# Low-rank second factors of two expert tiles, split into two 64-row groups of the array

### Which function is being tuned?

```python
def _fused_linear(x, W, qa, qb, scale, w):
    out = x @ W.T
    a = jnp.einsum('th,krh->tkr', x, qa)
    b = jnp.einsum('tkr,khr->tkh', a, qb)
    mix = jnp.einsum('tkh,tk->th', b, w)
    return out + scale[None, :] * mix

def expert(muW, gW, gqa, gqb, gs, uW, uqa, uqb, us, dW, dqa, dqb, ds, w):
    xe = x + w @ muW.T
    gate = jax.nn.silu(_fused_linear(xe, gW, gqa, gqb, gs, w))
    up = _fused_linear(xe, uW, uqa, uqb, us, w)
    return _fused_linear(gate * up, dW, dqa, dqb, ds, w)
```

### What was edited?

The second factors of tiles 0 and 1 take only the 64 rows that are not zero: rows 0 to 63 for tile 0 and 64 to 127 for tile 1. Both stand together, behind the four weight products of the two tiles, expert by expert. Tile 2 keeps all 128 rows. The semaphore `gu_full` is counted up once per expert for tiles 0 and 1, so the waits on it get new values.

```diff
+def ranked(g, t):
+
+    before = 3 * g if g <= F else 3 * F + 5 * (g - F)
+    return before + (t + 1 if g < F else t + 3)
...
-                    act.wait_ge(S["gu_full"], 3 * g + 1)
+                    act.wait_ge(S["gu_full"], ranked(g, 0))
...
-                    act.wait_ge(S["gu_full"], 3 * g + 3)
+                    act.wait_ge(S["gu_full"], ranked(g, 2))
...
-                    dve.wait_ge(S["gu_full"], 3 * g + 2)
+                    dve.wait_ge(S["gu_full"], ranked(g, 1))
...
-                    for t in range(3):
-                        for f, _, col in experts_of(q, i):
-                            o = pb[BG[t]][:, col]
-                            for kt in range(KT):
-                                MM(o, weights(f, every, C_GU + kt * 384 + t * P, P), xe[g % 2][:, kt, col],
-                                   start=kt == 0, stop=False)
-                            last = MM(o, weights(f, every, C_QB + t * P, P), aw[g % 2][:, col], start=False, stop=True)
-                        last.then_inc(S["gu_full"], 1)
+                    def straight(t, f, col):
+                        for kt in range(KT):
+                            MM(pb[BG[t]][:, col], weights(f, every, C_GU + kt * 384 + t * P, P), xe[g % 2][:, kt, col],
+                               start=kt == 0, stop=False)
+
+                    def ranked(t, f, col, rows):
+                        return MM(pb[BG[t]][:, col], weights(f, rows, C_QB + t * P, P), aw[g % 2][rows, col],
+                                  start=False, stop=True)
+
+                    for f, _, col in experts_of(q, i):
+                        for t in range(2):
+                            straight(t, f, col)
+                        ranked(0, f, col, slice(0, 64)).then_inc(S["gu_full"], 1)
+                        ranked(1, f, col, slice(64, P)).then_inc(S["gu_full"], 1)
+                    for f, _, col in experts_of(q, i):
+                        straight(2, f, col)
+                        last = ranked(2, f, col, every)
+                    last.then_inc(S["gu_full"], 1)
```

### What did one profiled run look like?

The page is one execution under the profiler, slowest core; times in us unless marked ns, Lnnn a source line. Parts: engine busy times, 40 slices in busy tenths (PEclk is TensorE's granted clock), DMA queues, the critical chain, the costliest instruction groups (busy, mean ns, idle before and its releaser), DMA issues.

```text
span 376.6 us, 6369 instructions; the slowest of 8 cores (373.5 to 376.6 us)
## 1 busy us (share of the span) xinstructions
PE 340.8 (91%) x2139; PEld 300.8 (80%) x2139; DVE 251.9 (67%) x683; ACT 182.3 (48%) x379; POOL 157.3 (42%) x291
## 2 busy tenths in 40 slices
PE   5988999999997888979999899899888899979996
PEld 4767888888877778769887589787678888969995
DVE  2465445444599999967999667997767553454643
ACT  1242222111488568675588647595742847233110
POOL 8602112000006976619757339585199544002100
PEclk9689999999999999999999989999999999999999
DMA  7999997000025101512003210000012399000000
GB/s 175 225 325 325 289 326 196 39 2 0 3 46 150 30 0 58 146 31 77 2 1 78 92 57 0 1 2 3 3 54 56 100 289 279 13 3 0 2 2 14
DMA packets 13679, 32.87 MB, mean 87 GB/s; under 512 B 3408, under 2 KB 7248, under 8 KB 12112
## 3 DMA queue, kind: packets, MB, share of 16 engines
q1 hardware_dynamic: 13648, 32.47, 30.4%
HBM read 32.34 MB, written 0.13 MB: 86 GB/s over the span
## 4 chain that ended last, share of the span: by engine, by line
PE 66%; ACT 12%; DVE 12%; issue 5%; POOL 4%; POOLq 0%; ACTq 0%; DVEq 0%
PE pb L1616 8%; PE pb L1847 7%; PE pb L1705 7%; PE pb L1733 5%; PE pb L1618 4%; PE pb L1720 3%; PE pb L1642 3%; PE pb L1641 3%; PE pb L1603 2%; ACT arena L772 2%; DVE arena L1335 2%; DVE arena L1402 2%; PE pb L1852 2%; PE pb L1799 2%; PE pb L1860 2%
## 5 line engine op out<-in xcount | busy, mean ns | idle before, releaser
L640 POOL TENSOR_TENSOR arena<-arena 128x256 f32<-128x256 f32 x56 | 40.1, 737 | 51.2 <-ACT arena L900 28.5
L1402 DVE SCALAR_TENSOR_TENSOR arena<-pb,arena 128x255 f32<-128x255 f32 (+2 forms) x144 | 50.7, 423 | 7.5 <-ACT arena L839 7.5
L1705 PE MATMUL pb<-arena 128*128 128x192 f32 x224 | 46.7, 333 | 2.2 <-POOL arena L619 2.2
L616 POOL TENSOR_TENSOR arena<-arena 128x256 f32<-128x256 f32 x56 | 39.1, 698 | 18.3 <-PE pb L1705 18.3
L1733 PE MATMUL pb<-arena 128*128 128x128 f32 x192 | 33.3, 290 | 8.9 <-ACT arena L772 8.6
L1616 PE MATMUL pb<-arena 128*128 128x256 f32 (+1 forms) x192 | 39.5, 328 | 1.2 <-DVE arena L1119 1.2
L1733 PEld LDWEIGHTS pb<-arena 128*128 128x128 f32 x192 | 27.8, 193 | 14.2 <-ACT arena L772 11.7
L1705 PEld LDWEIGHTS pb<-arena 128*128 128x128 f32 x224 | 35.7, 190 | 4.0 <-POOL arena L619 3.5
L1847 PE MATMUL pb<-xnT,arena 128*128 128x256 f32 (+1 forms) x192 | 38.3, 345 | 0.6 <-ACT xnT L699 0.6
L1847 PEld LDWEIGHTS pb<-xnT,arena 128*128 128x128 f32 x192 | 31.6, 190 | 3.6 <-ACT xnT L699 0.9
L1720 PEld LDWEIGHTS pb<-arena 128*128 128x128 f32 x192 | 25.2, 191 | 11.5 <-issue 6.0
(11 more groups left out here) (220 smaller groups left out, 737.8 us busy)
## 6 DMA issues: line engine op xcount, KB each, us to landing
arena<-expert_w SPq DMA_DIRECT2D x12, 1088.0 KB, 17.8
arena<-head_w SPq DMA_DIRECT2D x4, 1536.0 KB, 9.5
arena<-expert_scale SPq DMA_DIRECT2D x12, 320.0 KB, 13.9
arena<-gate_w SPq DMA_DIRECT2D x4, 514.0 KB, 4.3
arena<-out_w SPq DMA_DIRECT2D x4, 512.5 KB, 4.7
arena<-route_w SPq DMA_DIRECT2D x12, 144.0 KB, 13.6
arena<-head_w SPq DMA_DIRECT2D x4, 256.0 KB, 3.4
shw<-shared_gu SPq DMA_DIRECT2D x1, 704.0 KB, 5.5
```

The lines of the kernel that those rows point to most:

```text
L616: nc.gpsimd.tensor_tensor(k2[:, :, 0:2 * nb], k2[:, :, 0:2 * nb], first.unsqueeze(3).broadcast_to([P, 2, 2 * nb, m]), ALU.mult).then_inc(S ...
L640: nc.gpsimd.tensor_tensor(r2, r2, by.unsqueeze(3).broadcast_to([P, QH, nb, m]), ALU.mult).then_inc(S["kr_scaled"], 1)
L1402: V.scalar_tensor_tensor(out=whole, in0=shifted_in, scalar=small[:, hp, h, 4 * z + i:4 * z + i + 1], in1=whole, op0=ALU.mult, op1=ALU.add) ...
L1705: last = MM(bank[:, hh].rearrange("p z (n m) -> p z n m", m=m), krp[l % 2][:, h, :], later, start=True, stop=True)
```

### How fast was the old version?

| | value |
|---|---|
| time, median of 3 | 378.65 us |
| the profiled execution's own time | 378.46 us |
| its span on the slowest core | 376.6 us |
| TensorE busy | 340.8 us (91%) |
| VectorE busy | 251.9 us (67%) |
| ScalarE busy | 182.3 us (48%) |
| TensorE's share of the chain of waits | 66% |
| L1616, products with the weights | 192 instructions, 39.5 us busy |
| L1618, products with the second factors | 96 instructions, 23.5 us busy |

### What was predicted before the run?

The prediction took TensorE to bound both expert passes. From 378.65 us it took off 1.3 for overlap and added 3.2 for leaving and 0.6 for entering half height: 381.15, so 381.2 us, range 376.8 to 384.5 us.

### Did it help?

Run time stayed within half a per cent, up by 0.32%.

The changed kernel takes 379.37 us (median of 20 runs); the kernel before, run beside it, takes 378.19 us (median of 20). The ratio is 1.0032 with a 95% interval of 1.0022 to 1.0041: slower, by 1.2 us.

A forecast was written before the change was run, and what follows sets the result against it.

The forecast's parts named there:

- TensorE bounds both expert passes: Both expert passes: TensorE is busy 46.84 of 48 us and 22.97 of 23 us, so its gains or losses reach the end.
- the new order costs nothing: Gate's SiLU: moving tile 0's last product behind tile 1's delays it, but tile 2 still releases the next stage; no cost.
- leaving half height costs 0.2 us: Way back to full-height matmuls in both expert passes: 0.2 us each, 16 times, 3.2 us, read from the router.
- at most one instruction of four hides behind another: Low-rank products of tiles 0 and 1, issued in order: overlap at most 2.6 us, half of it had, 1.3 us.
- rival with full overlap: Row groups overlap in full and the router's gap is peculiar to its small matmuls: 376.0 us; chance of faster 0.25.
- entering half height costs 0.6 us: Way into the 64-row matmuls in both expert passes: between 0 and 3.2 us, not shown in the router; 0.6 us taken.

### Why was the prediction wrong in size and right in direction?

The kernel got slower by 1.2 us, where 2.5 us were forecast (381.2 us from 378.65). Main cause: each stay of TensorE at half height (a run of 64-row matmuls between full-height ones) costs 0.39 us, in and out together, and there are 16 of them, 6.2 us; the overlap of the two row groups gives back 5.1 us. With the second factors of both tiles in one row group, so that the price stays and the overlap goes (tile 1 then lacks its low-rank part), the kernel took 384.81 us. With each half-height product in a stay of its own, 32 instead of 16 and no overlap, it took 391.99 us in a single run. "The passes' lengths" below are the distances from the first to the last product with the gate and up weights in each expert pass.

- That TensorE bounds both expert passes, so that its gains and losses pass whole into the end: right. The passes' lengths sum to 1.10 us more, the time grew by 1.2 us.
- That the new order costs nothing though the gate's SiLU starts later: right. With the order alone changed and all rows kept, the ratio to the kernel before was 0.9993 (0.9981 to 1.0005), while ScalarE waited 53.4 us for the gate instead of 42.0.
- That leaving half height costs 0.2 us: right in size, and partly by luck in its reading. The prediction took how late the first full-height load starts in the router, 0.2 us behind the last 64-row matmul. In the changed kernel this lateness is 0.30 us in the first pass and 0.20 us in the second, yet the price is 0.2 us in both: the first two matmul steps across the change take 0.31 and 0.32 us where 0.217 is usual, and 0.20 and 0.21 us where 0.11 is usual. The Trainium skill, "TensorEngine Tiling (Array Packing)", section "Key Properties", states that "Changing tiling mode (not just tile) drains the TensorE". The trace agrees in so far as the next weight load, which otherwise starts beside the last matmul, waits 0.30 us in the first pass and 0.20 us in the second; ends of matmuls are modelled, so it doesn't show that the array is empty by then.
- That at most one instruction of four hides behind another, and half of that is had, 1.3 us: this step failed. It took the engine to issue both instructions of tile 0 and then both of tile 1. The trace has two loads starting together (0.19 us for both) and the matmuls in two pairs, so two of four hide, 0.42 us per expert of the 0.43 us that two instructions take in the first pass. Moving the second tile into the first one's row group cost 5.1 us, four times the forecast gain. The forecast's rival with full overlap, 376.0 us, also had only one of four. The same section of the Trainium skill states that different tiles can execute loads and matmuls in parallel; the trace agrees: four half-height loads take 0.30 us in two groups and 0.73 us in one.
- That entering half height costs 0.6 us over all 16 stays, as its price was hidden behind a semaphore in the router: this step failed too. Entering is as dear as leaving. 32 stays without overlap lengthened the passes by 12.47 us, 0.39 us each, of which the way in is about 0.2 us; over 16 stays that is 3.1 us where 0.6 were taken. The trace of the kernel before held a sign of it, in the router:

```profile
15.81 1.07 PE L1536 MATMUL pb<-xnT,shw 128*128 128x256 f32 x3
16.80 0.52 PEld L1558 LDWEIGHTS pb<-onehot,arena 64*128 64x128 f32 x4 [0.33 <-issue]
```

The last full-height matmul starts at 15.81 + 1.07 - 0.38 = 16.50, the load 0.30 us later, and its 0.33 us of idle time is put down to no wait. It is 0.33 us on all eight cores. On five of them the profile names ScalarE as what ended it, but on every core the semaphore was set before that matmul started.

The two errors had opposite signs: 3.8 us of gain not seen (5.1 against 1.3), and 2.4 us of price not seen (6.2 against 3.8). That the forecast change (2.5 us) came within 1.3 us of the measured one is owed to that, and so is its direction: with the gain alone put right, the same sum would have ended 1.3 us below the kernel before.

The sum with the measured terms: per expert of the first pass 0.39 - 0.42 = -0.03 us, eight times; per expert of the second 0.39 - 0.22 = +0.17 us, eight times; together +1.1 us. The price of a stay is the same in both passes, and the gain goes with the columns per product, 256 against 128. With the row groups in the first pass alone the first pass kept its gain of 0.26 us, the second was as long as before, and the ratio was 1.0004 (0.9992 to 1.0015). And because the price is one of the stay, putting both experts' half-height products of a second-pass step together, four stays fewer, made the second pass 1.57 us shorter and the kernel faster than before: 377.57 us, ratio 0.9985 (0.9976 to 0.9995).

### What carries over to other kernels?

Split a product with half its rows zero into row groups only where one stay at half height hides more than it costs: here, with f32 at a granted clock of 1.00, 0.39 us for the round trip, against 0.11 us per hidden instruction of 128 columns and 0.217 us per one of 256. Collect all half-height products of a step behind one another before going back, and count the instructions that hide (an f32 product is two of them). A price seen at only one end of a change between full and half height should be put on both ends until a trace shows otherwise. Busy shares of TensorE hardly show it (91% before and after); look for the idle time ahead of the weight loads.

### What did the runs show of the hardware?

- The price of a stay at half height is 0.39 us with matmuls of 256 columns and of 128 alike (6.28 us and 6.19 us for 16 stays each), about half of it at each end. It is paid in two slow matmul steps per end: one across the change, and the next.
- Two row groups run truly side by side, weight loads included: four loads in 0.30 us against 0.73 us in one group, in the first pass.
- The two instructions of an f32 product in one group pair up with the two of the other, although the source issues one product after the other. The two of a pair start less than 0.01 us apart in the trace. The records don't say which tile an instruction belongs to, so how the pairing comes about stays open.
- Without overlap a product at half height costs what it costs at full height: the stay's price alone explains both kernels without overlap (3.14 and 3.09 us for eight stays each, 6.28 and 6.19 for 16).
